# Six more weight pieces parted by GpSimd beside the first mixer, in quarter operations, and six fewer by VectorE between the expert blocks

## The chip, the cores and the metric

One core of a Trainium2 chip runs the whole program as one launch. The metric is device time in microseconds; smaller is better. The kernel before was timed in three runs: 1186.34, 1189.14 and 1190.71 us, median 1189.14. The profile is of one further execution.

## The reference, cut to what matters

Two layers work on `x` (16 images, 512 channels, 24 x 12 positions, so 4608 tokens). Each layer is a mixer and then experts:

```
x = x + mixer_l(ln_c(x))      # pooled to 3x3 patches, a selective scan over 9 steps, upsampled
t = tokens of x
t = t + experts_l(ln_t(t))    # layer 0: token i goes to expert i % 4 (512 -> 2x512 -> 512)
                              # layer 1: a router picks 2 of 8 experts (512 -> 2x256 -> 512)
```

All of it is float32. A float32 product is made of three TensorE matmuls over parts: a value is parted into a high part (rounded to the engine's float32r) and a low part, which is the value less its high part. For the weights that parting is work of its own: ScalarE writes the high part, then another engine subtracts.

## The kernel before, in words

The tokens are handled in two halves of 2304. In layer 0 a half's experts are four, and each takes 24 slots of 12 matmuls (`USES`), so a half is 96 slots (`FFN`). All engines run through one common count of slots s, from `FIRST` = -89 to 192, and every helper stage ("beside", class `Beside`) yields the slot at which it is due; a stage's code at slot k is issued on its engine after what is due earlier, and in the order of the list of stages when due at the same slot. On each engine the program order is thus written out by hand, and each engine runs it in order, waiting on semaphores.

The stages that matter here:

- **The first mixer**, `mixer(0, 0, FIRST + 29, dense)`, of the first half's tokens. Its end, `y_ready`, is L1552 on VectorE (DVE); then the out projection (PE L819), `gHL` (ACT L1161, DVE L1556), the upsampling into X (PE L832, DVE L1565), the token statistics (PE L842, DVE L1570), the inverse root of the variance by GpSimd (POOL L632), its spread into rows (POOL L640, L643, PE L852), and the normalised tokens `xnH`, `xnL` (DVE L1782, L1787, L1794; ACT L1247). Before its end stand: ACT's `Silu` (L1117), the store and the broadcast load of B and C (`bc_dram` L1124, `Bb` L1134), ACT's decay factors `a1` (L1154), and on DVE the products `db` (L1508), the scans (L1521), the weighting (L1527) and a sum that PE makes through the identity (L810).
- **The second image half's pooling**, `patch(0, 1, FIRST + 27, 0.7)`, runs beside it: PE L740 and L747, ACT copies L1099, DVE statistics L1422, POOL inverse roots L609, DVE L1408.
- **The experts' slots** from s = 0: PE L719 to L721, ACT L1254 and L1259, DVE L1802, L1807, L1813. Beside the first half's slots runs the second mixer `mixer(0, 1, 6, dense)`, in which GpSimd makes `db` (L626).
- **The weights' ring.** `ring` has four places (`RING`) of 2 x 1024 columns. What goes through it is either one of the 24 blocks of layer 0's weights (each used by PE from its place in the first half, and loaded again parted in the second) or one of the 24 pieces of layer 1's weights, which are only parted and stored for later. Each takes this path: SP loads it raw (512 KB, L462, or two DMAs of 256 KB, L469 or L474), ACT writes the high part (`high_parts`, L1226), then the low part is subtracted in place, and SP stores both (1 MB, `store_parted`, L480). `ring_schedule` (L118) gives each a slot: pieces 0 to 5 at -24 to -13, blocks 0 to 3 at -11 to -4, pieces 6 to 15 between the first half's blocks (8 slots apart, from 14), pieces 16 to 23 in the second half. A slot is raised to where the place is free: the predecessor in the same place has been used (a block) or 9 slots have gone by (a piece).
- **Who subtracts.** The first `EARLY` of the order (those with a slot below 0: six pieces and four blocks) are GpSimd's (`low_parts`, L659), one operation of 128 x 1024 each; its first one waits for `y_ready`, so that GpSimd works after the first mixer's scans. The later ones are DVE's (L1820), due at slot + 4.
- **The dues.** ACT's high part and GpSimd's low part are due at the slot itself for the first four places, and 3 slots (`PART`) later for all that reuse a place. A store is due `STORE` = 6 slots after the slot, in SP's queue, in the ring's order: SP stops at a store until the low part is there, and at a load until its place has been stored and used.
- Before slot 0, on ACT, `gHL` (L1161) is due at slot -22, on GpSimd the inverse root L632 at slot -10.

Of the kernel before, what the change touches and what calls it, by code (L numbers as in the profile page):

```python
# [24 lines left out]
PIECE = 1024  # L25
# [22 lines left out]
RING = 4  # L48
AHEAD = 3
PART = 3  # L50
STORE = 6
TG = TL // FC
HB = E0 * PE0
LG = 2
# [55 lines left out]
def block_used(q):  # L110

    n, m = q // PE0, q % PE0
    if m < KC:
        return n * USES + 2 * (pair_at(n, m, FC - 1) + 1)
    return n * USES + (m + 1) * 2 * FC


def ring_schedule():  # L118

    blocks = [(2 * q - 12 if q < RING else 4 * q - 11, q, None) for q in range(2 * HB)]  # L120
    pieces = [(-24 + 2 * i, None, i) for i in range(6)]
    pieces += [(8 * i + 14, None, 6 + i) for i in range(10)]
    pieces += [(FFN + 10 * i + 4, None, 16 + i) for i in range(8)]
    order = []
    for slot, q, n in sorted(blocks + pieces, key=lambda part: part[0]):
        if len(order) >= RING:
            before = order[-RING]
            free = before[0] + 9 if before[1] is None else block_used(before[1])
            slot = max(slot, free)
        order.append((slot, q, n))  # L130
    return order


def metaformer(nc, x, c_mat, c_ind, c_up, c_rout, pe_W, vec_hid, in_W, vec_inner, a_log, xproj, dt_W, out_W,
               w_ffn, router, out):
    f32, f32r, i32 = mybir.dt.float32, mybir.dt.float32r, mybir.dt.int32
    ALU, ACT, AX = mybir.AluOpType, mybir.ActivationFunctionType, mybir.AxisListType
# [6 lines left out]
    xn_dram = [nc.dram_tensor(f"xn_dram_{h}", (HALF, CH), f32, kind="Internal").ap() for h in range(2)]  # L144
    y_dram = [nc.dram_tensor(f"y_dram_{h}", (2 * HALF + NMC * P, CH), f32, kind="Internal").ap() for h in range(2)]
    places = ring_schedule()
    place_of = {q: i for i, (_, q, _) in enumerate(places) if q is not None}
    splits = [(slot, q, n, i) for i, (slot, q, n) in enumerate(places) if q is None or q < HB]
# [5 lines left out]
    with ctx:  # L154
        def sb(name, shape, dt=f32, life=ctx):
            return life.enter_context(nc.sbuf_tensor("sb_" + name, shape, dt))

        def sem(name):
            return ctx.enter_context(nc.semaphore(name))
# [31 lines left out]
        raw = sb("raw", [P, RING, 2, PIECE], f32, landing)  # L191
# [77 lines left out]
        negA = sb("negA", [P, JC, NS])  # L269
        MR = sb("MR", [P, FC, 2, TG])  # L270
        statT = sb("statT", [2 * TG, E0, P // E0])

# [67 lines left out]
        hi_done, lo_done, lo_late, used = sem("hi_done"), sem("lo_done"), sem("lo_late"), sem("used")  # L340
# [98 lines left out]
        def _(sp):  # L439
# [36 lines left out]
            def store_parted(r):  # L476
                _, q, n, i = splits[r]
                low_there(sp, r)
                to = w1_dram[n] if q is None else w0_dram[q]
                sp.dma_start(to, ring[:, i % RING, :, :].bitcast(f32)).then_inc(ring_stored[i % RING], 16)  # L480

            def weights():
                parted = 0
                for i, (slot, q, n) in enumerate(places):
                    while parted < len(splits) and splits[parted][0] + STORE <= slot:
                        yield splits[parted][0] + STORE
                        store_parted(parted)
# [10 lines left out]
                while parted < len(splits):  # L498
                    yield splits[parted][0] + STORE
                    store_parted(parted)  # L500
# [102 lines left out]
        def _(pool):  # L603
# [8 lines left out]
            def mixer(l, h, at, pace):  # L612
# [15 lines left out]
                if l == 0:  # L628
                    for g in range(FC):
                        yield step(63 - (1 - h) * 13 + 11 * g - 11 * g * h)  # L630
                        pool.wait_ge(lve_ready, h * FC + g + 1)
                        pool.tensor_tensor(MR[:, g, 0, :], VE[:, g * TG:(g + 1) * TG], half_neg[:, 0:TG], ALU.pow)\  # L632
                            .then_inc(lrs_ready, 1)
                        if h == 0:
                            full = (P, TG, P // E0)
                            to = [rmb[:, a, :].rearrange("p (t i) -> p t i", t=TG) for a in range(2)]
                            if g:
# [4 lines left out]
                            pool.wait_ge(masked, 2 * g + 1)  # L642
                            pool.tensor_tensor(to[1], to[0], MV[:, g * TG:(g + 1) * TG, 0].unsqueeze(2).broadcast_to(full),  # L643
                                               ALU.mult).then_inc(masked, 1)
# [7 lines left out]
            def low_parts():  # L652
                for r, (slot, q, n, i) in enumerate(splits[:EARLY]):
                    yield slot + PART * (i >= RING)
                    pool.wait_ge(hi_done, r + 1)
                    if r == 0:
                        pool.wait_ge(y_ready, 1)
                    to = ring[:, i % RING, :, :]
                    pool.tensor_tensor(to[:, 1, :], raw[:, i % RING, 1, :], to[:, 0, :].bitcast(f32), ALU.subtract)\  # L659
                        .then_inc(lo_done, 1)  # L660

            def gather(i):
                h, m, r = i // NM, i % NM, i % XSR
# [13 lines left out]
            def put(i):  # L677
# [6 lines left out]

            beside = [Beside(part) for part in (
                low_parts(), patch(0, 0, FIRST), mixer(0, 0, FIRST + 29, dense), patch(0, 1, FIRST + 27, 0.7), mixer(0, 1, 6, dense),
                patch(1, 0, FFN, 0.45), mixer(1, 0, FFN + 13, tight))]
            for s in range(FIRST, 2 * FFN):
# [1313 lines left out]
```

## Time and profile before

| | |
|---|---|
| runs | 1186.34, 1189.14, 1190.71 us, median 1189.14 |
| the profiled execution: span from first to last instruction | 1183.2 us, granted TensorE clock 0.940 |
| its own time beside the span | not listed apart; the runs lie 3.1 to 7.5 us above the span |
| busy: PE, DVE, ACT, POOL | 1037.4, 741.8, 477.4, 281.6 us (88, 63, 40, 24% of the span) |
| DMA | 261.60 MB, mean 221 GB/s |
| stores of parted weights / loads of raw weights | 48 of 1 MB; 24 of 512 KB and 48 of 256 KB |

A row of the timeline gives an instruction's (or a merged run's) start, its length, engine, line, out<-in and shape, how many, and in brackets the idle time of the engine just before it and what ended it. A release by "DMA" or another engine is what came last. PE is TensorE, PEld its weight loads, DVE is VectorE, ACT ScalarE, POOL GpSimd, SPq and ACTq the queues that issue DMAs.

### The profile page before, as it was taken

The page shows a single profiled execution, that of the slowest core. Times are in us where ns is not written, and L with a number is a line of the kernel's source. Part 1 is how long each engine was busy: PE and PEld are TensorE (multiplying, and loading weights), DVE is VectorE, ACT ScalarE, POOL GpSimd, SP SyncE. Part 2 cuts the span into 40 slices and gives each one's busy share as a digit, 9 for nine tenths or more (in the row PEclk, how much of TensorE's full clock was granted, in tenths as well). Part 3 has the DMA queues.
Part 4 walks back from the last instruction along what each step waited for, and adds up shares of the span by engine and source line. Part 5 has one row for each costly group of instructions (what it writes and reads, how often), then busy time and mean ns, then how long its engine had stood idle before and what let it go on. Part 6 is the DMA issues. An engine that isn't in the chain of part 4 may idle for free. (4 is left out here: it accounts for less than half of the span.)

```text
span 1183.2 us, 18118 instructions
## 1 busy us (share of the span) xinstructions
PE 1037.4 (88%) x5916; PEld 869.4 (73%) x5916; DVE 741.8 (63%) x1449; ACT 477.4 (40%) x987; POOL 281.6 (24%) x264
## 2 busy tenths in 40 slices
PE   6877789778899997789988999889979999999985
PEld 3555688768797797689986677667857888888863
DVE  5776759998867567867785433675558334444327
ACT  3362227422343235226503334632752344443333
POOL 1104502100100003002102332631432444433421
PEclk9976799889999999899989999999988999999996
DMA  8426738677698366445744447453671689996568
GB/s 278 160 68 251 249 109 299 210 239 237 223 342 309 113 214 217 169 173 204 249 188 170 178 161 264 177 196 100 241 273 56 223 323 337 352 339 207 188 248 311
DMA packets 94662, 261.60 MB, mean 221 GB/s; under 512 B 10040, under 2 KB 48408, under 8 KB 78704
## 3 DMA queue, kind: packets, MB, share of 16 engines
q1 hardware_dynamic: 59800, 173.78, 41.0%
q0 software_dynamic: 14624, 48.64, 11.6%
q10 hardware_dynamic: 20152, 38.02, 10.2%
q8 instruction: 55, 0.90, 0.3%
q14 instruction: 31, 0.25, 0.1%
HBM read 168.59 MB, written 91.82 MB: 220 GB/s over the span
## 5 line engine op out<-in xcount | busy, mean ns | idle before, releaser
L719 PE MATMUL ps<-sb_xnH,sb_ring 128*128 128x288 f32 x512 | 163.0, 318 | 17.3 <-DVE sb_sg L1802 7.6
L1012 PE MATMUL ps<-sb_w,sb_xtH 128*128 x344 | 153.4, 446 | 12.9 <-DVE sb_hh L1862 10.9
L720 PE MATMUL ps<-sb_xnH,sb_ring 128*128 128x288 f32 x512 | 154.8, 302 | 0.0
L721 PE MATMUL ps<-sb_xnL,sb_ring 128*128 128x288 f32 x512 | 154.3, 301 | 0.0
L1855 DVE TENSOR_TENSOR sb_xtL<-ps,sb_xtH 128x512 fp32r<-128x512 f32 x86 | 59.4, 691 | 143.9 <-ACT sb_xtH L1291 143.8
L682 POOL DMA_INDIRECT y_dram<-sb_ysb,sb_target x86 | 87.2, 1014 | 241.9 <-ACT sb_ysb L1311 225.1
L1014 PE MATMUL ps<-sb_w,sb_xtH 128*128 x344 | 138.9, 404 | 0.0
L1013 PE MATMUL ps<-sb_w,sb_xtL 128*128 x344 | 138.7, 403 | 0.0
L719 PEld LDWEIGHTS ps<-sb_xnH,sb_ring 128*128 128x128 f32 x512 | 99.8, 195 | 22.6 <-DVE sb_sg L1802 8.6
L673 POOL DMA_INDIRECT sb_xs<-xn_dram,sb_source x86 | 89.2, 1037 | 69.4 <-DVE sb_source L1758 43.8
L720 PEld LDWEIGHTS ps<-sb_xnH,sb_ring 128*128 128x128 f32 x512 | 100.1, 195 | 2.7 <-issue 2.6
L721 PEld LDWEIGHTS ps<-sb_xnL,sb_ring 128*128 128x128 f32 x512 | 99.9, 195 | 0.0
L719 PE MATMUL ps<-sb_itH,sb_ring 128*128 128x288 f32 x256 | 82.0, 320 | 16.5 <-DVE sb_itL L1807 7.6
L1311 ACT ACTIVATE sb_ysb<-ps 128x512 f32<-128x512 f32 x86 | 51.3, 596 | 102.6 <-PE ps L1034 89.6
L1012 PEld LDWEIGHTS ps<-sb_w,sb_xtH 128*128 128x128 f32 x344 | 66.7, 194 | 25.0 <-issue 16.6
L1254 ACT ACTIVATE sb_sg<-ps 128x288 f32<-128x288 f32 x64 | 26.1, 408 | 137.9 <-PE ps L721 125.9
L1014 PEld LDWEIGHTS ps<-sb_w,sb_xtH 128*128 128x128 f32 x344 | 66.6, 194 | 15.5
L720 PE MATMUL ps<-sb_itH,sb_ring 128*128 128x288 f32 x256 | 77.8, 304 | 0.0
L721 PE MATMUL ps<-sb_itL,sb_ring 128*128 128x288 f32 x256 | 77.5, 303 | 0.0
L1032 PE MATMUL ps<-sb_w,sb_htH 128*128 x172 | 72.5, 421 | 4.4 <-issue 2.7
L1013 PEld LDWEIGHTS ps<-sb_w,sb_xtL 128*128 128x128 f32 x344 | 67.2, 195 | 8.4
L1862 DVE TENSOR_TENSOR sb_hh<-sb_sgt,ps 128x256 f32<-128x256 f32 x86 | 36.0, 419 | 58.5 <-ACT sb_sgt L1298 58.2
(247 smaller groups left out, 2283.7 us busy)
## 6 DMA issues: line engine op xcount, KB each, us to landing
w_dram<-sb_ring SPq DMA_DIRECT2D x48, 1024.0 KB, 5.0
sb_w<-w_dram SPq DMA_DIRECT2D x48, 1024.0 KB, 7.1
sb_ring<-w_dram SPq DMA_DIRECT2D x24, 1024.0 KB, 6.6
sb_raw<-in_w_ffn SPq DMA_DIRECT2D x24, 512.0 KB, 5.9
sb_raw<-in_w_ffn SPq DMA_DIRECT2D x48, 256.0 KB, 5.5
sb_X<-in_x SPq DMA_DIRECT2D x16, 576.0 KB, 8.7
sb_g<-y_dram ACTq DMA_DIRECT2D x18, 512.0 KB, 8.8
xn_dram<-sb_XN ACTq DMA_DIRECT2D x14, 512.0 KB, 5.0
```

The costliest lines, as they stand in the source:

```text
L673: pool.indirect_dma_start(xs[:, r, :], None, xn_dram[h], bass.IndirectOffsetOnAxis(ap=source[:, h, m:m + 1], axis=0))\
L682: pool.indirect_dma_start(y_dram[h], bass.IndirectOffsetOnAxis(ap=target[:, h, m:m + 1], axis=0), ysb[:, r, :], None).then_inc(y_stored[r] ...
L719: pe.matmul(out_ap, w[0], xh, start=start, stop=False)
L720: pe.matmul(out_ap, w[1], xh, start=False, stop=False)
L721: return pe.matmul(out_ap, w[0], xl, start=False, stop=stop)
L1012: pe.matmul(PS[:, 1, :], xtH[:, i % 2, k, :], wh, start=k == 0, stop=False)
L1013: pe.matmul(PS[:, 1, :], xtL[:, i % 2, k, :], wh, start=False, stop=False)
L1014: last = pe.matmul(PS[:, 1, :], xtH[:, i % 2, k, :], wl, start=False, stop=k == KC - 1)
L1032: pe.matmul(PS[:, 3, :], htH[:, i % 2, k, :], wh, start=k == 0, stop=False)
L1311: act.activation(ysb[:, i % 2, :], PS[:, 3, :], ACT.Copy).then_inc(y_out, 1)
L1855: v.tensor_tensor(xtL[:, i % 2, :, :], PS[:, 0, :].rearrange("p (k n) -> p k n", n=P), xtH[:, i % 2, :, :].bitcast(f32), ALU.subtract).the ...
L1862: v.tensor_tensor(hh[:, :], sgt[:, :], PS[:, 1, 1:512:2], ALU.mult).then_inc(h_ready, 1)
```

## The change

Six pieces (`SOON`) are put at slots -56, -54, ... of the ring's order; the next six keep the slots -24 to -14, and four instead of ten are left between the first half's blocks, at 62, 70, 78 and 86. With the raising, the ring's order becomes: pieces 0 to 5 at -56, -54, -52, -50, -47, -45; pieces 6 to 11 at -24, -22, -20, -18, -15, -13; blocks 0 to 3 as before; blocks 4 to 18 with no piece between them (block 7 at 17 instead of 20, block 8 at 21 instead of 24, block 9 at 25 behind no piece); from slot 64 on all as before. `EARLY` grows from ten to sixteen. GpSimd parts the first six without waiting for `y_ready`, each in four operations of 128 x 256; the wait now stands ahead of the seventh. The seventh to tenth now reuse a place, so they are due 3 slots later than the first four were.

```
+SOON = 6
 def ring_schedule():
     blocks = [(2 * q - 12 if q < RING else 4 * q - 11, q, None) for q in range(2 * HB)]
-    pieces = [(-24 + 2 * i, None, i) for i in range(6)]
-    pieces += [(8 * i + 14, None, 6 + i) for i in range(10)]
+    pieces = [(-56 + 2 * i, None, i) for i in range(SOON)]
+    pieces += [(-24 + 2 * i, None, SOON + i) for i in range(6)]
+    pieces += [(8 * i + 62, None, SOON + 6 + i) for i in range(10 - SOON)]
     pieces += [(FFN + 10 * i + 4, None, 16 + i) for i in range(8)]
...
                 for r, (slot, q, n, i) in enumerate(splits[:EARLY]):
                     yield slot + PART * (i >= RING)
                     pool.wait_ge(hi_done, r + 1)
-                    if r == 0:
+                    if r == SOON:
                         pool.wait_ge(y_ready, 1)
                     to = ring[:, i % RING, :, :]
-                    pool.tensor_tensor(to[:, 1, :], raw[:, i % RING, 1, :], to[:, 0, :].bitcast(f32), ALU.subtract)\
-                        .then_inc(lo_done, 1)
+                    for a in range(0, PIECE, PIECE // 4 if r < SOON else PIECE):
+                        part = slice(a, a + PIECE // 4 if r < SOON else PIECE)
+                        last = pool.tensor_tensor(to[:, 1, part], raw[:, i % RING, 1, part],
+                                                  to[:, 0, part].bitcast(f32), ALU.subtract)
+                    last.then_inc(lo_done, 1)
```

## Rows read from the trace of the kernel before

**Rows 1.** Busy time by stretch: us, PE, PEld, DVE, ACT, POOL (x), clock, DMA, GB/s.
```profile
60.00:95.00 35.00, 25.91 (x117) 19.14 (x115) 26.53 (x51) 21.90 (x66) 1.70 (x2) 0.72 0.18 57
95.00:118.00 23.00, 16.43 (x61) 11.30 (x62) 14.28 (x31) 5.76 (x7) 14.07 (x6) 0.69 0.84 318
200.00:240.00 40.00, 30.96 (x209) 29.93 (x207) 37.43 (x43) 20.05 (x52) 5.84 (x4) 0.91 0.71 225
240.00:280.00 40.00, 33.72 (x209) 29.32 (x210) 34.25 (x44) 10.46 (x17) 0.00 (x0) 0.91 0.71 242
```

**Rows 2.** DVE's timeline in the first mixer's scans.
```profile
73.59 1.43 DVE L1508 TENSOR_TENSOR sb_db<-sb_dx,sb_Bb 128x576 f32<-128x576 f32 x2
74.94 2.60 DVE L1521 TENSOR_TENSOR_SCAN sb_a<-sb_a,sb_db 128x576 f32<-128x576 f32 x2
...
78.77 1.42 DVE L1527 TENSOR_TENSOR sb_a<-sb_a,sb_Bb 128x576 f32<-128x576 f32 x2
...
88.82 1.36 DVE L1521 TENSOR_TENSOR_SCAN sb_a<-sb_a,sb_db 128x576 f32<-128x576 f32 x1 [1.82 <-issue]
```

**Rows 3.** PE's timeline: the sums of the first mixer; the first expert's first matmul.
```profile
79.58 13.93 PE L810 MATMUL ps<-sb_a,sb_mats 128*128 128x72 f32 x64 [5.38 <-DVE sb_a L1527]
...
136.36 0.38 PE L719 MATMUL ps<-sb_xnH,sb_ring 128*128 128x288 f32 x1
```

**Rows 4.** Whom PE waited for in the second expert, 193 to 257 us: us, times, longest.
```profile
PE ps L719 <- DVE sb_ring L1820: 6.4, 2, 4.7
PE ps L819 <- issue: 5.5, 1, 5.5
PE ps L719 <- DVE sb_X L1813: 2.0, 1, 2.0
```

**Rows 5.** The low parts on DVE by line: ns min/median/max.
```profile
L1820 DVE TENSOR_TENSOR sb_ring<-sb_raw,sb_ring x38: 1191/1218/2442, 173.0 to 590.3; 128x1024 fp32r<-128x1024 f32 x38
```

**Rows 6.** ACT's timeline from the first mixer's Silu to gHL.
```profile
60.15 1.28 ACT L1117 ACT_TABLE_LOAD   x1
...
88.64 1.99 ACT L1226 ACTIVATE sb_ring<-sb_raw 128x1024 fp32r<-128x1024 f32 x2
100.28 1.21 ACT L1161 ACTIVATE sb_gHL<-ps 64x512 fp32r<-64x512 f32 x2 [9.65 <-PE ps L819]
```

**Rows 7.** DMA issues by line, from issue to landing, all four mixers: L1124, then L1134.
```profile
DMA to landing us min/median/max: 1.4/3.4/4.6
...
DMA to landing us min/median/max: 5.6/6.6/7.6
```

**Rows 8.** DVE beside GpSimd: DVE's timeline.
```profile
130.12 2.92 DVE L1794 TENSOR_TENSOR sb_xnL<-sb_xr,sb_xnH 128x1152 fp32r<-128x1152 f32 x1
...
151.19 1.36 DVE L1794 TENSOR_TENSOR sb_xnL<-sb_xr,sb_xnH 128x1152 fp32r<-128x1152 f32 x1 [1.23 <-ACT sb_xnH L1247]
...
207.70 2.44 DVE L1820 TENSOR_TENSOR sb_ring<-sb_raw,sb_ring 128x1024 fp32r<-128x1024 f32 x1
```

**Rows 9.** POOL's timeline at the same times.
```profile
129.46 8.12 POOL L659 TENSOR_TENSOR sb_ring<-sb_raw,sb_ring 128x1024 fp32r<-128x1024 f32 x3 [5.51 <-ACT sb_ring L1226]
...
207.50 1.55 POOL L626 TENSOR_TENSOR sb_db<-sb_dx,sb_Bb 128x576 f32<-128x576 f32 x1 [3.36 <-DVE sb_a L1521]
```

**Rows 10.** POOL's timeline from the first mixer's end.
```profile
95.76 4.65 POOL L659 TENSOR_TENSOR sb_ring<-sb_raw,sb_ring 128x1024 fp32r<-128x1024 f32 x2 [27.70 <-DVE sb_yz L1552]
102.51 2.37 POOL L659 TENSOR_TENSOR sb_ring<-sb_raw,sb_ring 128x1024 fp32r<-128x1024 f32 x1 [2.10 <-ACT sb_ring L1226]
...
114.48 2.34 POOL L659 TENSOR_TENSOR sb_ring<-sb_raw,sb_ring 128x1024 fp32r<-128x1024 f32 x1 [1.95 <-ACT sb_ring L1226]
118.20 1.79 POOL L632 TENSOR_TENSOR sb_MR<-sb_VE,sb_half_neg 128x9 f32<-128x9 f32 x1 [1.38 <-DVE sb_VE L1578]
120.08 0.80 POOL L640 TENSOR_TENSOR sb_rmb<-sb_mats,sb_MR 128x288 f32<-128x288 f32 x1
120.96 0.68 POOL L643 TENSOR_TENSOR sb_rmb<-sb_rmb,sb_MV 128x288 f32<-128x288 f32 x1
```

## The prediction

> **What bounds the kernel now.** I read the busy times by stretch first, then the timelines of DVE, PE, POOL and ACT around the first mixer, then whom PE waits for in the experts. Up to the experts no engine is full; DVE has 26.53 of 35 us from 60 to 95 [rows 1], in a single chain that runs through the first mixer. From 73.59 DVE goes through products, scans and weightings with hardly a gap, PE's sums start when the first weighting lets them, at 79.58, and run for 13.93 us, and DVE has one gap of 1.82, a wait for ACT that PE released [rows 2, 3]. The first expert's matmul starts at 136.36 [rows 3]. DMA is busy 0.18 of the time from 60 to 95 us and 0.84 from 95 to 118, at 318 GB/s [rows 1]: room before the mixer's end, none after it. In the first half's experts DVE is the tight one beside the second mixer: 37.43 of 40 us from 200 to 240, while PE has 30.96; after that the two are level, 34.25 and 33.72 [rows 1]. PE's waits in the second expert go to low parts of the ring (6.4), to the second mixer's end on DVE (5.5) and to DVE's adding into X (2.0) [rows 4].
>
> **What it takes from the experts.** Six low parts leave DVE, at 1.218 each [rows 5] 7.3 us, and with them six high parts of 1.0 on ACT [rows 6], six loads and six stores. One lies ahead of the second mixer's scans, where DVE has other gaps: I take 0.8. Two lie where DVE is 94% busy [rows 1]: the full 2.4. One falls at that mixer's end, 1.2. The last two lie where PE and DVE are level: 1.5 of 2.4. Sum 5.9. The 6.4 us for ring parts goes too, block 8 and 9 being due 3 and 4 slots earlier, but it isn't added: DVE's program must still pass, and PE would wait for the next thing DVE is late with, the hidden products. So the lower bound is 2.4, and the upper all of PE's listed waits, 13.9 [rows 4], with the 1.2, 0.8 and 1.5 behind and ahead of them: 17.4. I take 5.9, nearest to the busy row.
>
> **What it adds before the first mixer's scans.** The first four high parts are due on ACT at slots -56 to -50. The third comes just ahead of the table load and `Silu` at 60.15 [rows 6], in a queue without a gap there: +1.0, which reaches PE's projections, B and C, and the softplus. The others fall into ACT's waits for PE, and GpSimd's first four pieces push its small inverse roots for the pooling back by 1 to 2 us, covered as PE asks for them later; if that cover is gone, up to 1.5 more. On SP's queue, in the order store 0, load 3, store 1, load 4, store 2, load 5, store 3, the stores of 1 MB now run beside the write of B and C and their broadcast load. The spread of the same two DMAs over the four mixers is 1.4 to 4.6 and 5.6 to 7.6 us [rows 7], so 0 to 5.2 more; I take 2.0, one load beside one store. The raw data of these pieces are asked for as soon as a place is stored, ahead of ACT's need.
>
> **GpSimd beside the scans.** High parts four and five come between ACT's decay factors, at about 75 and 79 us (their 2.0 us fit into the lead that these have), so pieces four and five, eight quarter operations, fall on DVE's products, scans and weightings. All of these read two SBUF operands. The rows show what happens then: `xnL` takes 1.36 alone and 2.92 when it starts 0.66 into a GpSimd operation; a DVE low part takes 2.44 instead of 1.22, GpSimd having begun 0.2 earlier an operation of 1.55; and GpSimd's three parts at 129.46 take 8.12, 1.1 more than 3 x 2.34, so they wait in turn [rows 5, 8, 9, 10]. The one that comes second stands until the other is through. A quarter, 128 x 256, costs from 2.34 / 4 = 0.59 to the 0.68 of 128 x 288 [rows 10]; I take 0.62. Short operations shorten each wait, not the sum: 8 x 0.62 = 5.0. Seven of them come ahead of the first weightings that PE's 13.93 us wait for, 4.4; the eighth hides behind PE. If Bb is late, the first one or two pass before DVE starts; so the price is 4.4 without the late load and 2.0 + 3.0 with it, plus the 1.0. Bounds: 1.0 (no wait falls on the chain) to 7.5 (the load later by 4, four quarters after it, less what overlaps); I take 6.0 at `y_ready`, as a load beside the stores is the likelier, by the spread of its landings [rows 7].
>
> By the rows GpSimd's operation ends at 209.05, and DVE's 2.44, less 1.22 of its own, puts its start at 208.92 [rows 5, 8, 9]: no pause at the hand-over. The Trainium skill (SBUF — State Buffer, section "A bandwidth-pool intuition that's wrong (but worth ruling out)") has the blocked side go on some 115 ns after the other's end; by that, eight hand-overs would cost 0.9 more, and the forecast would be 1195. The trace does not bear it out here.
>
> **After the first mixer.** GpSimd's seventh part takes the place that the first has now. The first two high parts stand ready at 88.64, before `gHL`, so the first low part starts at 95.76; the seventh's high part is due at -21, behind `gHL` at -22, which ends at 101.49 [rows 6, 10]. The low part then starts at 102.5, 6.8 later. Now the sixth ends 18.7 us after the first's end (98.1 to 116.8) [rows 10], in a stretch where DMA is full [rows 1], and the tenth to twelfth run through the same loads and stores. So the twelfth ends at about 123.6, not 116.8. Behind it in GpSimd's queue stands the inverse root that now starts at 118.20 [rows 10]: 5.4 later. Then come rows, PE and the normalised tokens, in order; DVE had up to 1.2 of slack towards the root but none towards the rows made from it, which PE waits for. I take +4.9 at the first expert. Bounds: 0, if six parts ran back to back from 102.5 (6 x 2.34 ends at 116.6), to 6.8. The blocks that follow are late by as much, with the 3 us of a slot pair in hand.
>
> **The sum** against the profiled execution, whose span of 1183.2 is all that the page gives: + 6.0 + 4.9 - 5.9 = + 5.0. Behind the first half nothing waits for these pieces, and every engine goes on in its program order, so the shift reaches the end whole. The median of the runs is 1189.14, 5.9 above the span; on it the forecast is **1194**. Six pieces' DMAs only move; their HBM bytes stay.
>
> **Rivals.** A measurement of this kernel can tell about 0.5%, 5.9 us, from no change.
> - *The lock finds gaps* (0.22): the quarters pass while DVE waits or reads PSUM. Then 1.0 + 4.9 - 5.9 = 0, 1189. For it: quarters can slip in where a whole part cannot. Against it: from 73.59 DVE has one gap of 1.82 [rows 2].
> - *PE's waits collapse* (0.20): with blocks 7 to 9 due earlier, the second expert's waits go as a whole, being a spiral of PE waiting for the ring and DVE for PE. Then 10.9 - 17.4 = -6.5, 1183, and faster. For it: 6.4 us are put down to the ring [rows 4]. Against it: DVE's 94% [rows 1]. It decides if DVE has over 4 us of idle time in that stretch now.
> - *The experts give nothing back* (0.18): the freed DVE time in the first half turns into waits for PE, in the slots where the two are level, so the gain is about 1. Then 10.9 - 1.0 = +9.9, 1199, slower. For it: outside 200 to 240 PE is as busy as DVE [rows 1]. It decides once PE's matmuls and upsampling, not DVE, end last in each slot.
> - That the six do not get done early is excluded as far as I see: raw data and places are free and GpSimd has 1.70 us of work from 60 to 95 [rows 1].
>
> **The numbers.** The forecast has 0.40, its own range 1190 to 1198, a little over half of it within 0.5%. Faster: 0.20. Within 0.5%: 0.22 + 0.22 = 0.44. Slower: 0.18 + 0.18 = 0.36. The range goes from 1180, under the rival that is faster, to 1202, over the slower one by 3 for a lock and a load that cost their upper bounds.
>
> **What would show it.** Right: in the changed profile DVE's scans and products of the first mixer stretch by some 0.6 each, PE's sums start near 85, the inverse root L632 starts over 10 us later than 118.20 and right behind a low part, the first matmul of the experts near 147, and from there the half's four experts take some 6 us less than before, without the waits for L1820 in the second expert. Wrong: an unstretched chain to 96 us, a root that still waits for DVE and not in GpSimd's queue, or a half that is over 10 us shorter.

## The result and the profile after

The changed kernel takes 1195.37 us (median of 11 runs, 1190.27 to 1200.6). The kernel before, run beside it, takes 1184.45 (median of 11 runs, 1179.9 to 1190.71). The ratio is 1.0085, 95% interval 1.0065 to 1.0105: slower by 0.85%, clear of the noise. A second comparison of the same two kernels gave 1.0055 (1.0029 to 1.0082). The forecast of 1194 is near the measured time and its range holds it, but as a difference it was + 5 us on a base of 1189.14, and measured were + 10.9 and, the second time, + 7.6 (medians). So part of its nearness is luck: a difference too small on a base too high. Over more runs the kernel before lies at 1184 to 1187. The forecast put 5.9 us between span and run; the changed kernel's profiled execution took 1195.22 with a span of 1193.4, 1.8 above its span. So the execution profiled before was one of about 1185, not 1189, and the sum should have been set on that.

**Where the time went.** The table sets the rows of each trace against those of the kernel before. The start varies by itself: PE's first matmul of the patch tokens (L768 of the kernel before, at 49.71) comes 0.6 us earlier to 1.2 us later in the thirteen other traces. The changed kernel alone shows both, -0.59 and +0.74, so the shift is not the change's. From that mark to the write of B and C every kernel with three or more early pieces takes 0.88 or 0.89 more than before, and every one with two 0.00. So each number is a row's time, less that row's time before, less that kernel's own shift in the first column. "Rest" is what the stretch from the end of layer 0's experts to the end of the span takes more than before.

| kernel | start | write of B, C issued | DVE's products start | PE's sums start | mixer ends | first expert | half 1 ends | layer 0's experts end | rest |
|---|---|---|---|---|---|---|---|---|---|
| before, us | 49.71 | 65.03 | 73.59 | 79.58 | 95.61 | 136.36 | 363.80 | 621.19 | 562.05 |
| after | -0.59 | +0.88 | +3.53 | +7.16 | +7.16 | +12.06 | +7.44 | +7.12 | +3.64 |
| after_again | +0.74 | +0.89 | +4.19 | +7.24 | +7.25 | +13.05 | +7.87 | +7.11 | +0.86 |
| e1_two_after | +1.23 | +0.89 | +4.51 | +4.51 | +4.53 | +16.07 | +10.77 | +10.71 | -0.65 |
| e2_ready | +0.87 | +0.88 | +3.27 | +6.36 | +6.38 | +6.97 | +0.73 | +0.29 | -0.79 |
| e3_whole | +0.89 | +0.89 | +3.51 | +7.42 | +7.42 | +13.02 | +10.72 | +11.31 | +1.92 |
| e4_four | +1.07 | +0.88 | +4.15 | +4.15 | +4.16 | +4.21 | +6.45 | +3.85 | +3.11 |
| e5_four_late | +1.06 | +0.89 | +0.97 | +0.97 | +0.98 | +0.97 | +1.23 | +0.39 | +2.40 |
| e6_two_last | -0.45 | 0.00 | +1.48 | +1.48 | +1.50 | +0.84 | -2.52 | -2.45 | +3.10 |
| e7_two_first | +0.94 | 0.00 | +1.60 | +1.60 | +1.60 | +1.47 | +2.89 | +1.23 | +0.68 |
| e8_two_late | -0.60 | 0.00 | +0.08 | +0.08 | +0.09 | +0.51 | -3.21 | -5.61 | +1.20 |
| e9_four_mid | -0.34 | +0.88 | +0.94 | +0.94 | +0.94 | +1.04 | -2.92 | -5.66 | -0.69 |
| e10_four_end | -0.41 | +0.89 | +0.94 | +0.94 | +0.94 | +0.93 | -0.80 | -3.13 | +0.32 |
| e11_two_busy | -0.45 | 0.00 | +0.09 | +0.09 | +0.11 | +0.10 | -0.06 | -0.85 | +4.71 |

ACT's timeline of the changed kernel, ahead of the scans:

```profile
59.44 1.05 ACT L1231 ACTIVATE sb_ring<-sb_raw 128x1024 fp32r<-128x1024 f32 x1
60.50 1.28 ACT L1122 ACT_TABLE_LOAD   x1
...
65.32 0.33 ACTq L1129 DMA_DIRECT2D bc_dram<-sb_bc  x1
...
70.47 0.35 ACTq L1139 DMA_DIRECT2D sb_Bb<-bc_dram  x1
70.87 0.38 ACT L1144 ACTIVATE sb_ab<-sb_ab 128x216 f32<-128x216 f32 x1 [1.87 <-DMA bc_dram<-sb_bc]
```

The third early high part stands right ahead of the table load, and the write of B and C is issued 0.88 later. Then ACT waits 1.87 us for that write to land before it can issue the broadcast load. The DMA issues by line, from 40 to 110 us (KB each, us from issue to landing), show that the 9 KB write was what came late. In the kernel before it landed after 1.4 us and the load after 5.6; in the second trace of the changed kernel both came late, after 4.4 and 7.4.

```profile
sb_Bb<-bc_dram ACTq DMA_DIRECT2D x1, 1152.0 KB, 6.0
...
bc_dram<-sb_bc ACTq DMA_DIRECT2D x1, 9.0 KB, 5.1
```

DVE's timeline in the scans, against [rows 2], and POOL's and PE's at the same time:

```profile
76.53 2.50 DVE L1513 TENSOR_TENSOR sb_db<-sb_dx,sb_Bb 128x576 f32<-128x576 f32 x2 [1.15 <-DMA sb_Bb<-bc_dram]
78.95 3.61 DVE L1526 TENSOR_TENSOR_SCAN sb_a<-sb_a,sb_db 128x576 f32<-128x576 f32 x2
82.48 2.40 DVE L1513 TENSOR_TENSOR sb_db<-sb_dx,sb_Bb 128x576 f32<-128x576 f32 x2
84.81 2.47 DVE L1532 TENSOR_TENSOR sb_a<-sb_a,sb_Bb 128x576 f32<-128x576 f32 x2
87.20 2.59 DVE L1526 TENSOR_TENSOR_SCAN sb_a<-sb_a,sb_db 128x576 f32<-128x576 f32 x2
```

```profile
76.49 10.18 POOL L663 TENSOR_TENSOR sb_ring<-sb_raw,sb_ring 128x256 fp32r<-128x256 f32 x8 [7.57 <-ACT sb_ring L1231]
109.33 7.02 POOL L663 TENSOR_TENSOR sb_ring<-sb_raw,sb_ring 128x1024 fp32r<-128x1024 f32 x3 [22.66 <-ACT sb_ring L1231]
...
127.18 2.35 POOL L663 TENSOR_TENSOR sb_ring<-sb_raw,sb_ring 128x1024 fp32r<-128x1024 f32 x1 [1.36 <-ACT sb_ring L1231]
129.50 1.79 POOL L634 TENSOR_TENSOR sb_MR<-sb_VE,sb_half_neg 128x9 f32<-128x9 f32 x1
```

```profile
86.14 13.93 PE L815 MATMUL ps<-sb_a,sb_mats 128*128 128x72 f32 x64 [10.01 <-DVE sb_a L1532]
...
147.82 0.38 PE L724 MATMUL ps<-sb_xnH,sb_ring 128*128 128x288 f32 x1
```

As long as GpSimd has quarters, each DVE pair is about 1.0 longer than in [rows 2]; the next scans are at 2.59 again. The stores and loads, which also run near, are not what stretches them. Over the first stretched pair the DMA engines are idle (first row: us; busy of PE, PEld, DVE, ACT, POOL; clock; DMA share, GB/s). In e5, below, which has no quarters there, they are busy 0.90 of the time beside the same pairs (second row), and these take 1.43, 2.60, 1.40 and 1.42:

```profile
76.50:78.95 2.45, 0.00 (x0) 0.00 (x0) 2.42 (x3) 2.45 (x10) 2.45 (x3) 0.50 0.00 0
```

```profile
75.60:82.00 6.40, 0.87 (x6) 0.72 (x7) 6.40 (x9) 6.12 (x26) 0.00 (x0) 0.63 0.90 369
```

PE's sums start late and still take 13.93 [rows 3]. Behind the mixer GpSimd sits idle until 109.33 for a high part, and the inverse root L634 runs right behind the twelfth low part, 11.3 later than in [rows 10].

PE's waits from the first expert to the end of the half's experts (us, times, longest), the changed kernel's:

```profile
PE ps L870 <- DVE sb_MR L1588: 6.4, 3, 3.3
PE ps L724 <- DVE sb_sg L1807: 6.0, 4, 4.0
PE ps L724 <- DVE sb_itL L1812: 3.7, 2, 2.3
PE ps L724 <- DVE sb_X L1818: 3.5, 3, 2.1
PE ps L724 <- DVE sb_ring L1825: 3.0, 2, 1.7
PE ps L837 <- DVE sb_X L1570: 2.3, 2, 2.0
PE ps L824 <- issue: 2.2, 1, 2.2
```

Waits for low parts fall from 9.4 us in that stretch before to 3.0, in the second expert from 6.4 [rows 4] to none; waits for the hidden products (`sg`, `itL`) rise from 3.7 to 9.7. With the rows not shown the sum falls by 3.9 only, from 34.5 to 30.6.

### The profile page after: what moved, and what is told of

It is laid out like the page before. It is cut to its first block and busy times, and to the rows that moved or that the text cites. A ratio compares the mean times of both kernels' runs of the same rounds, so it can differ in the third digit from the quotient of the medians.

```text
span 1193.4 us, 18136 instructions
## 1 busy us (share of the span) xinstructions
PE 1040.7 (87%) x5916; PEld 873.2 (73%) x5916; DVE 741.0 (62%) x1443; ACT 475.8 (40%) x987; POOL 304.8 (26%) x288
```

## The experiments

All are edits of the changed kernel, and every ratio is to the kernel before.

**e1_two_after** takes GpSimd's quarters away from the scans.

```
-                    if r == SOON:
+                    if r == 4:
                         pool.wait_ge(y_ready, 1)
```

> Pieces four and five keep their early high parts, but their low parts wait on GpSimd for the first mixer's end, so that no quarter runs beside that mixer's products, scans and weightings. Theory (GpSimd's quarters hold up DVE's operations on two SBUF operands): the scans and products have their length of before again (1.40 to 2.60 instead of 2.40 to 3.61), PE's sums start near 82.6 instead of 86.14, the mixer ends near 98.6 (3.6 earlier than in the changed kernel, still 2.9 later than before, for the late B and C), and in spite of two more low parts behind the mixer the first expert starts some 4 us earlier, near 144. Time: 3 to 4 us below the changed kernel, about 1.004 of before. Rival (the stretching comes from the DMA traffic of the stores and loads): the operations stay stretched, the mixer ends near 102, the two parts come on top, and the first expert starts 3 to 5 us later, near 152.

Measured: 1.0076 (1.0044 to 1.0108). DVE's timeline, then GpSimd's:

```profile
79.33 1.43 DVE L1513 TENSOR_TENSOR sb_db<-sb_dx,sb_Bb 128x576 f32<-128x576 f32 x2 [2.63 <-DMA sb_Bb<-bc_dram]
80.68 2.60 DVE L1526 TENSOR_TENSOR_SCAN sb_a<-sb_a,sb_db 128x576 f32<-128x576 f32 x2
```

```profile
101.52 5.49 POOL L663 TENSOR_TENSOR sb_ring<-sb_raw,sb_ring 128x256 fp32r<-128x256 f32 x8 [30.78 <-DVE sb_yz L1557]
```

Scans and products are at their old lengths, and PE's sums start 5.99 behind the products, as before, instead of 9.61. With the DMA rows of e5 above, this shows the lock: GpSimd's operations, not the DMA traffic, stretch DVE's. The mixer still ends 4.5 late, not 2.9: the load of B and C landed 1.0 later than in the changed kernel. My guess for the rest was wrong: the first expert starts 16.07 late. SP's queue stops at the stores of the two moved pieces and issues the three loads behind them 20 us later than in the changed kernel (first row the changed kernel's, then e1's), so the seventh high part waits for its data, and the twelfth low part and the root come late with it:

```profile
87.06 2.47 SPq L464 DMA_DIRECT2D sb_raw<-in_w_ffn  x3
```

```profile
107.40 2.47 SPq L464 DMA_DIRECT2D sb_raw<-in_w_ffn  x3
113.38 1.06 ACT L1231 ACTIVATE sb_ring<-sb_raw 128x1024 fp32r<-128x1024 f32 x1 [6.14 <-DMA sb_raw<-in_w_ffn]
```

In the trace two parts moved behind the mixer cost more than the lock that they avoid; the times don't tell these two kernels apart.

**e2_ready** lets the seventh to tenth pieces' high parts stand ahead of `gHL`.

```
+        def late(r):
+            return r >= RING and not SOON <= r < SOON + RING
...
-                    yield slot + PART * (i >= RING)
+                    yield slot + PART * late(r)
```

(The last edit in both the low parts on GpSimd and the high parts on ACT.)

> The changed kernel, but the seventh to tenth pieces are due without the delay of three slots, as the first four are in the kernel before, so that their high parts stand ahead of the gated tokens gHL on ScalarE. Theory (the rest of the delay behind the mixer is the low parts waiting for high parts behind gHL, and the inverse root queued behind the twelfth): the first low part behind the mixer starts at about 102.4, when the mixer ends, and not at 109.33; the root L634 starts near 125 instead of 129.50, the first expert near 143 instead of 147.8, and the time falls by 4 to 5 us against the changed kernel, to about 1.0045 of before. Rival (the full DMA queues, and not gHL, set the end of the twelfth part): the first low parts start early, the tenth to twelfth still end near 129, and the time stays within 1 us of the changed kernel, 1.008.

Measured: 1.0022 (1.0000 to 1.0045). POOL's timeline:

```profile
103.01 4.64 POOL L666 TENSOR_TENSOR sb_ring<-sb_raw,sb_ring 128x1024 fp32r<-128x1024 f32 x2 [14.47 <-DVE sb_yz L1560]
...
121.72 2.35 POOL L666 TENSOR_TENSOR sb_ring<-sb_raw,sb_ring 128x1024 fp32r<-128x1024 f32 x1 [2.14 <-ACT sb_ring L1234]
126.08 1.79 POOL L637 TENSOR_TENSOR sb_MR<-sb_VE,sb_half_neg 128x9 f32<-128x9 f32 x1 [2.01 <-DVE sb_VE L1586]
```

The low parts start when the mixer ends, the root waits for DVE again, and between mixer and first expert 0.6 is left of the 4.9 to 5.8. The largest avoidable part of the loss is this due time, not the lock.

**e3_whole** makes each early part one operation.

```
-                    for a in range(0, PIECE, PIECE // 4 if r < SOON else PIECE):
-                        part = slice(a, a + PIECE // 4 if r < SOON else PIECE)
+                    for a in range(0, PIECE, PIECE):
+                        part = slice(a, a + PIECE)
```

> The six early low parts as one operation of 128 x 1024 each instead of four of 128 x 256. Theory (what DVE stands still for is the sum of GpSimd's time beside it, not the length of one operation): four of the two whole operations' 2 x 2.35 = 4.7 us stand against 3.6 to 4.1 us of waiting that the eight quarters cost, since DVE's own operation goes on between two quarters only by standing for the next; PE's sums start within 0.7 us of the changed kernel's, taken from the same point of the start, and the time is the same, 1.007 to 1.010. Rival (short operations are what makes it bearable): DVE stands for longer in each wait, PE's sums start 1.5 us or more later, and the time is 1.010 to 1.011. Rival (whole operations are cheaper since a quarter has 0.11 us of its own on top): PE's sums start 0.7 us or more earlier.

Measured: 1.0055 (1.0030 to 1.0080). From the products' start to PE's sums 3.91 are added, against 3.63, 3.05 and 3.09 in the three traces with quarters. DVE's timeline:

```profile
78.00 3.18 DVE L1513 TENSOR_TENSOR sb_db<-sb_dx,sb_Bb 128x576 f32<-128x576 f32 x2 [1.55 <-DMA sb_Bb<-bc_dram]
81.10 4.75 DVE L1526 TENSOR_TENSOR_SCAN sb_a<-sb_a,sb_db 128x576 f32<-128x576 f32 x2
85.77 1.40 DVE L1513 TENSOR_TENSOR sb_db<-sb_dx,sb_Bb 128x576 f32<-128x576 f32 x2
```

Two long stands instead of eight short ones: the short operations save 0.3 to 0.9 us of the lock, and nothing in the time that the measurement can tell.

**e4_four** parts four pieces early, so that none is left for the scans, with e2's due times.

```
-SOON = 6
+SOON = 4
...
-    pieces += [(8 * i + 62, None, SOON + 6 + i) for i in range(10 - SOON)]
+    pieces += [(8 * i + 14 + 8 * SOON, None, SOON + 6 + i) for i in range(10 - SOON)]
```

> Four pieces early instead of six, and the next four due without the delay as in the run before this one. No quarter then falls on the first mixer's scans. Theory: the mixer ends only 2.5 to 3 us later than before (the late load of B and C beside the stores), near 98.4; the first expert starts by as much later, near 139.3; the experts give back two thirds of the 4.6 that they gave, 3; so the time is level with the kernel before, 0.999 to 1.002. Rival (six pieces' gain comes from the last two that leave, the ones in the busy stretch): the experts give back under 1 and the time is 2 us above before, 1.002. Rival (the lock plays no part and the whole delay of the mixer is from DMA): the mixer ends near 101.

Measured: 1.0047 (1.0023 to 1.0070), a miss. The mixer ends 4.16 late, 3.3 of it from B and C (the write landed after 2.5 us, the load after 8.9), and the half's experts give nothing back: they take 2.2 more.

**e5_four_late** is e4 with the early stores held until that load has landed.

```
+            def store_at(r):
+                return splits[r][0] + STORE if r >= SOON else -26
...
+                if r == 0:
+                    sp.wait_ge(bc_in, 16)
...
-                    while parted < len(splits) and splits[parted][0] + STORE <= slot:
-                        yield splits[parted][0] + STORE
+                    while parted < len(splits) and store_at(parted) <= slot:
+                        yield store_at(parted)
```

> As the four-piece kernel, but SyncE holds the stores of the four early pieces until the broadcast load of B and C has landed. Theory (of the mixer's delay 2.5 to 3 us are stores that share the DMA engines with the write and the broadcast load of B and C): the load lands when it did before, DVE's products start near 73.9 instead of 76.5, the mixer ends at 95.6 to 96.0, the first expert starts within 0.6 of the kernel before, at 136.4 to 137, and with 3 us given back by the experts the time is 2 to 3 us below before, 0.9975 to 0.998. Rival (the load is late for another reason, such as ScalarE issuing it behind the high parts): the products start near 76.5 still and the time is that of the four-piece kernel.

Measured: 1.0007 (0.9988 to 1.0026). The DMA issues from 64 to 78 us:

```profile
w_dram<-sb_ring SPq DMA_DIRECT2D x4, 1024.0 KB, 7.1
sb_Bb<-bc_dram ACTq DMA_DIRECT2D x1, 1152.0 KB, 5.7
bc_dram<-sb_bc ACTq DMA_DIRECT2D x1, 9.0 KB, 1.4
```

The stretch from write to products is as long as before (0.97 - 0.89 = 0.1 more), so the late B and C is shown to be a collision with the stores and the loads behind them. The 0.9 that stays is the third high part. But four pieces less between the experts are worth nothing: 0.97 late at the first expert, 1.23 at the half's end. So which of the six carry the return?

**e6_two_last** and **e7_two_first** part two pieces early and take two from between the experts, the last two or the first two of the six.

```
-SOON = 6
+SOON = 2
...
-    pieces += [(8 * i + 62, None, SOON + 6 + i) for i in range(10 - SOON)]
+    pieces += [(slot, None, SOON + 6 + i) for i, slot in enumerate((14, 22, 30, 38, 62, 70, 78, 86))]
```

(In e7 the list is 30, 38, 46, 54, 62, 70, 78, 86; both with e2's due times.)

> Two pieces early instead of six, the next four due without the delay, and of the ten pieces between the expert blocks the two due at slots 46 and 54 are the ones that go. Two early high parts come ahead of nothing that ScalarE is late with, both stores have landed before the write of B and C, and no quarter falls on the scans, so the first mixer ends within 0.5 us of the kernel before, taken from the same point of the start (pooled tokens of the first half, 39.06 there), and the first expert too. Theory (the experts' return comes from the last two of the six, as the four-piece kernels, which lack these two, gave back nothing): the half's experts get 4 us shorter and the time is 3 to 5 us below before, 0.996 to 0.9975. Rival (the return needs all six gone, each giving its share): 1.5 us shorter, 0.9985 to 0.999. Rival (it was the late start of the experts that the half caught up with, not the pieces): nothing, 1.000.

> As the run before this one, but the two pieces that go from between the expert blocks are those due at slots 14 and 22. The first mixer and the first expert start as there. Theory (the last two of the six carry the return): the half's experts are within 1 us of before, time 0.999 to 1.001. Rival (each piece gives its share): 1.5 us shorter, 0.9985 to 0.999, the same as the run before this one.

Measured: 0.9993 (0.9967 to 1.0019) and 1.0013 (0.9991 to 1.0035). The times overlap. In the traces the half's experts get 3.4 shorter without the pieces of slots 46 and 54, and 1.4 longer without those of 14 and 22. But that difference is not one of waiting. The windows of the half's experts (busy as above, then the granted clock) of the kernel before, e6 and e7:

```profile
136.36:363.80 227.44, 192.17 (x1329) 181.84 (x1328) 179.62 (x254) 82.44 (x167) 18.56 (x13) 0.95 0.72 243
```

```profile
136.74:360.82 224.08, 190.39 (x1328) 180.60 (x1327) 177.18 (x252) 80.73 (x165) 18.15 (x13) 0.95 0.69 233
```

```profile
138.77:367.63 228.86, 195.31 (x1329) 185.53 (x1328) 178.01 (x252) 79.96 (x165) 19.91 (x13) 0.94 0.67 227
```

PE idles for 35.3, 33.7 and 33.6 us: 1.6 and 1.7 less than before, alike in both. What sets them apart is how long the same matmuls keep PE busy, 190.4 against 195.3. The table further down splits every kernel's half in this way. My expectation of a mixer within 0.5 of before missed: with two stores and three loads ahead of it the write of B and C still landed late (4.3 us), and the products start 1.5 late.

**after_again** is the changed kernel once more.

> The changed kernel itself, once more. In its first profile 6.5 us of the 10.2 stand at the end of the first layer's experts, and 3.7 more come up in the second layer, whose program the change leaves as it was; in the four experiments so far that stretch stood at -0.9, -0.8, +3.1 and +2.4 against the kernel before. Theory (that stretch varies from one execution to the next and has nothing to do with the change): another profile shows anything from -1 to +4 there. Rival (the change causes it): +3 to +4.5 again. In both the first expert starts 11 to 13 us later than before from the same point of the start, the half's experts give back 4 to 6, and the time is 1.006 to 1.011.

Measured: 1.0055 (1.0029 to 1.0082), and the rest of the program at + 0.86 this time. That layer's instructions are the same in all kernels, and its length goes from - 0.8 to + 4.7 against the first trace. The windows of that stretch (us; busy of PE, PEld, DVE, ACT, POOL; granted clock), first e11's, the longest, then after_again's:

```profile
619.90:1186.70 566.80, 520.09 (x2594) 413.64 (x2594) 280.72 (x619) 240.75 (x503) 196.90 (x198) 0.95 0.64 227
```

```profile
629.00:1192.00 563.00, 517.87 (x2595) 411.51 (x2594) 280.98 (x619) 241.33 (x503) 198.28 (x198) 0.96 0.64 228
```

The same number of matmuls keeps PE busy 2.2 us longer at the lower mean clock; DVE and ACT are as busy in both. So some of the variation goes with how long PE is granted 1.2 instead of 2.4 GHz there; the rest of it stays open. It isn't the change.

**e8_two_late** is e6 with e5's hold, and **e9_four_mid** and **e10_four_end** are e5 with other pieces taken out (38 to 62, and 46 to 70); **e11_two_busy** is e8 with 22 and 30 taken out.

```
e8    +SOON = 2
      ...
      +    pieces += [(slot, None, SOON + 6 + i) for i, slot in enumerate((14, 22, 30, 38, 62, 70, 78, 86))]
e9    +SOON = 4
      ...
      +    pieces += [(slot, None, SOON + 6 + i) for i, slot in enumerate((14, 22, 30, 70, 78, 86))]
e10   +SOON = 4
      ...
      +    pieces += [(slot, None, SOON + 6 + i) for i, slot in enumerate((14, 22, 30, 38, 78, 86))]
e11   +SOON = 2
      ...
      +    pieces += [(slot, None, SOON + 6 + i) for i, slot in enumerate((14, 38, 46, 54, 62, 70, 78, 86))]
```

> The two-piece kernel that drops the pieces at slots 46 and 54, with the two early stores (and the load behind them) held until the broadcast load of B and C has landed. Theory (what was left of its mixer's delay, 1.5 us with the products at +1.48, is loads and a store beside the write of B and C): the products start within 0.2 us of the kernel before, taken from the same point of the start, the first expert too, the half's experts give back 3.4 as in the run without the hold, and the time is 3 to 4 us below before, 0.9966 to 0.9975. Rival (the experts' return was the catching up of what the mixer had lost): they give back 2 at most, and the time is that of the run without the hold, 0.998 to 1.000.

> The four-piece kernel with held stores, but the four pieces that go from between the expert blocks are those due at slots 38, 46, 54 and 62 instead of 14, 22, 30 and 38. Theory (a piece's return depends on where it stands: nothing is gained ahead of the second mixer's end, all of it behind): the first expert starts 1.0 later than before, from the same point of the start, the half's experts give back 5 to 6, and the time is 4 to 5 us below before, 0.996 to 0.9966. Rival (46 and 54 alone carry the return): 3.4 come back, 0.998. Rival (each piece gives the same): 3, and no better than the kernel that drops 14 to 38, 1.000.

> As the run before this one, but the four that go are those due at slots 46, 54, 62 and 70. Theory: the first expert 1.0 later, 5 to 7 us given back (DVE and PE level there, and nothing of the second mixer left to wait for), 0.995 to 0.9966. Rival (46 and 54 alone): 3.4 come back, 0.998. Rival (behind slot 58 PE is the tight one, so that DVE's low parts at 62 and 70 cost nothing): the same 3.4.

> As the two-piece kernel with held stores, but the two pieces that go are those due at slots 22 and 30, beside the second mixer, where DVE is busy for 94% of the time in the kernel before. The forecast's step (a low part in that stretch is worth its whole 1.2 us): the half's experts give back 2.4, the time is 0.998. Theory (what is gained there is lost again at the second mixer's end, where PE waits for DVE's sums and normalisation): up to 2.4 us ahead at slot 44, within 1 us of the kernel before at slot 96, and 1.000.

Measured, in this order: 0.9984 (0.9961 to 1.0006), 0.9967 (0.9946 to 0.9988), 0.9971 (0.9948 to 0.9994) and 1.0008 (0.9982 to 1.0033). The intervals of e9 and e10 lie below 1, by little. With the hold, two early pieces cost the mixer 0.1. The next table splits what the half's experts take more or less than before (us) into PE's idle and busy time over the same 1328 or 1329 matmuls:

| kernel | pieces taken out of the half | half's experts | of it PE idle | PE busy |
|---|---|---|---|---|
| after | 14 to 54 | -4.6 | -4.1 | -0.5 |
| after_again | 14 to 54 | -5.2 | -2.0 | -3.2 |
| e1_two_after | 14 to 54 | -5.3 | -2.8 | -2.5 |
| e2_ready | 14 to 54 | -6.3 | -3.6 | -2.6 |
| e3_whole | 14 to 54 | -2.3 | -2.5 | +0.2 |
| e4_four | 14 to 38 | +2.2 | +1.3 | +1.0 |
| e5_four_late | 14 to 38 | +0.3 | +1.8 | -1.5 |
| e6_two_last | 46, 54 | -3.4 | -1.6 | -1.8 |
| e7_two_first | 14, 22 | +1.4 | -1.7 | +3.1 |
| e8_two_late | 46, 54 | -3.7 | -1.4 | -2.4 |
| e9_four_mid | 38 to 62 | -4.0 | -3.6 | -0.4 |
| e10_four_end | 46 to 70 | -1.7 | -1.8 | +0.1 |
| e11_two_busy | 22, 30 | -0.2 | -0.3 | +0.1 |

The busy column goes in the main with how long PE is granted 1.2 instead of 2.4 GHz, and the two traces of the changed kernel differ in it by 2.7. So less of e8's 3.7 belongs to the pieces than it seems: 1.6 of it is there at slot 8 already, ahead of anything that was taken out. There, behind a wait of 3.3 us, PE runs at 1.2 GHz in the kernel before, and also in e6, which lacks the same two pieces. In e8 it has the same wait and stays at 2.4 GHz. PE gets 14 matmuls through before, and 26 in e8:

```profile
153.80:157.20 3.40, 3.40 (x14) 2.94 (x14) 0.46 (x1) 0.74 (x2) 0.00 (x0) 0.50 0.02 3
```

```profile
153.60:157.00 3.40, 3.40 (x26) 3.26 (x26) 1.38 (x5) 0.74 (x2) 0.00 (x0) 1.00 0.02 3
```

What the half's time and PE's idle time both show is this: 22 and 30, where DVE was busiest, bring 0.2 to 0.3 (e11), and the first four together bring nothing (e4, e5). 46 and 54 take 1.4 to 1.6 off PE's waits; that the 3.4 to 3.7 by which these halves are shorter are all theirs is not shown. Every kernel without these two has a shorter half (by 1.7 to 6.3), and of the four that keep them only e11 has, by 0.2. The pieces' shares don't add up: 14 and 22 by themselves take 1.7 off the waits (e7), and with 30 and 38 out too the waits grow. Taking out two more beside 46 and 54 (e9, e10) gives back 4.0 and 1.7 in the half, not the 5 to 7 that I expected; whether 38, 62 and 70 are worth anything can't be told from these intervals. Of the 5.7 and 3.1 by which e9 and e10 are ahead at the end of layer 0's experts, 2.7 and 2.3 come up in the second half, where the pieces are the same in all kernels and the other traces range from 2.6 shorter to 0.6 longer.

Why some pieces return so little shows on DVE. First e11, then e8, ahead of the statistics `sb_ST` for which PE waits:

```profile
278.98 2.36 DVE L1833 TENSOR_TENSOR sb_ring<-sb_raw,sb_ring 128x1024 fp32r<-128x1024 f32 x2
281.26 1.29 DVE L1583 BATCH_NORM_STATS2 sb_ST<-ps 128x6 f32<-128x512 f32 x2
```

```profile
280.00 1.22 DVE L1833 TENSOR_TENSOR sb_ring<-sb_raw,sb_ring 128x1024 fp32r<-128x1024 f32 x1
281.14 1.29 DVE L1583 BATCH_NORM_STATS2 sb_ST<-ps 128x6 f32<-128x512 f32 x2
```

In e11 the piece of slot 46 and a block's part stand there together, and PE waits 3.24 for these statistics against 2.10 in e8 and before. In e5 a block's part, due earlier as places come free earlier, has slipped ahead of the addition of the upsampled tokens into X; DVE's and PE's timelines:

```profile
256.67 1.22 DVE L1833 TENSOR_TENSOR sb_ring<-sb_raw,sb_ring 128x1024 fp32r<-128x1024 f32 x1
257.81 1.41 DVE L1578 TENSOR_TENSOR sb_X<-sb_X,ps 128x576 f32<-128x576 f32 x2
```

```profile
258.61 1.20 PE L845 MATMUL ps<-sb_upM,sb_gHL 128*128 128x288 f32 x4 [1.97 <-DVE sb_X L1578]
```

PE also waits 1.04 for `gHL` there, ahead of which a high part now stands on ACT. At slot 44 of the half's 96 e5 and e11 have caught up 2.3 and 2.1 us since their first expert; at 48 e5 has lost 2.2 of it, and between 56 and 60 e11 has lost its 2.7. In e11 the wait explains 1.1; PE's matmuls behind it go from 0.29 to 0.43 us each, at the lower clock, which is part of the rest.

## Why the prediction came out as it did

- **The third high part: + 1.0.** Right, 0.88 in every kernel with three or more early pieces, 0.00 with two.
- **The late load: + 2.0.** Right in kind, too small: 2.65 and 3.3 in the two traces of the changed kernel (3.53 and 4.19 less 0.88), within the bound of 5.2 [rows 7]. The sum had priced one load beside one store. In the first trace it was the 9 KB write that came late (5.1 us instead of 1.4; the load took 6.0), in the second both (4.4 and 7.4), and in e4 mainly the load (8.9, above the 7.6 of the rows). e5 took all but 0.1 away.
- **The lock: + 3.0 behind a late load.** 3.63 and 3.05; without quarters 0.0 (e1, e4). The rival that the lock finds gaps is out. A quarter took 0.69 (5.49 for eight by themselves in e1), not 0.62, but DVE lost only some 0.52 per operation. From 76.49 to the end of the first two weightings, 87.28, 10.8 us passed, less than the 6.6 that DVE took for this work before, from 73.59 to 80.19, and 5.5 of quarters together. So no pause at the hand-overs is seen, though with 1.3 us of overlap a short one could hide. The Trainium skill (SBUF — State Buffer, section "A bandwidth-pool intuition that's wrong (but worth ruling out)") states its 115 ns for a DMA whose descriptors GpSimd can't write until DVE is through; between elementwise operations of the two this trace doesn't show it, and the measured difference decides.
- **After the mixer: + 4.9.** Measured 4.9 and 5.8, by the path foretold: a high part behind `gHL`, the root queued behind the twelfth part. e2 took all but 0.6 away.
- **The experts' return: - 5.9.** This is the step that failed, though its total came near: 4.6 and 5.2, and 2.3 to 6.3 with e1, e2 and e3, whose half has the same program. The step gave the first four pieces 4.4 of the 5.9, and 2.4 of that to the two where DVE is 94% busy. The runs show 0.2 for those two (e11), and for the four a half that is 0.3 to 2.2 longer (e5, e4), with PE idle for 1.8 and 1.3 more. The last two, put at 1.5, take 1.6 and 1.4 off PE's waits (e6, e8), so their term holds as far as waits tell. In the changed kernel PE idles for 4.1 and 2.0 less; which of the six, taken out together, bring the rest stays open. What is left of the return is PE's busy time, and the same program gave 0.5 and 3.2 of that. That the total came near is luck. A busy share told where DVE was full, not where PE would still be ahead ten slots later. The waits for low parts did become waits for the hidden products, as foretold. The rival that PE's waits collapse is out; the one that the experts give nothing back is out as a whole, and true of the first four by themselves.
- **The shift reaches the end whole.** + 7.4 and + 7.9 at the end of the half and + 7.1 at the end of layer 0's experts, against + 5.0 forecast. The remaining 0.9 to 3.6 comes up in layer 1, where the kernels don't differ.

So the forecast's likeliest side, within 0.5%, is not what came out, though the second comparison's interval reaches into it. The terms of the loss were 1 to 2 us short, the return about 1 us long and most of it put on pieces that give nothing, and the base 4 us high.

## What to carry to other kernels

Work moved to an idle engine carries its queue entries with it: here the stores, a due time behind an unrelated wait and the instruction queued behind the last part cost more than the moved arithmetic, and each could be taken away by a few lines. What a removed instruction gives back is read from what stands behind it on its engine and who waits for that, not from the engine's busy share; a lead that is gained before a common wait is lost at it. And before a difference of half a per cent is read from two traces, set them on a common mark behind the start, leave out the stretches in which the kernels are alike, and split the rest into the engine's waits and its busy time: here the clock moved the second by as much as the change moved the first.

## What the runs showed of the hardware

A 9 KB write took 5.1 us to land beside 1 MB stores and 512 KB loads, and 1.4 with the stores held. GpSimd's two-operand subtraction and DVE's two-operand products hold each other up both ways: eight quarters take 5.5 us alone and 10.2 beside the scans. The same layer, with the same instructions, took 561.3 to 566.8 us, and PE's own busy time in it moved with the granted clock. In half 1's experts the same matmuls kept PE busy for 189.0 us at a mean clock of 0.97 and for 195.3 at 0.94.
